# Weights laid out by the host: transposes on the chip removed, splits moved, in a four-stage hybrid kernel

### What is the reference?

```python
out @ W_o                                            # output projection, added to x, normalised
z = xf @ proj_w.T + proj_b                           # routing, 8 experts, 2 of them per token
kept_w, kept_pair = top_k(wmat, cap)                 # capacity: 1280 pairs per expert
h  = gelu(einsum('ecd,ehd->ech', xe, fc1_w) + fc1_b) # fc1_w [8, 512, 256]
oe = einsum('ech,edh->ecd', h, fc2_w) + fc2_b        # fc2_w [8, 256, 512]
sh = gelu(xf @ sh1_w.T + sh1_b) @ sh2_w.T + sh2_b    # shared expert, sh1_w [1024, 256]
```

### What does the change do?

The host gives the weights in the layout that the matmul wants. TensorE's transposes of weights and the copies behind them are gone in the rotary stage, in `project_out` of L3, in `route` of L2 and in `roomy_experts`; the splits read the loaded weight. The bias columns come in one load instead of one for each expert. The weights of the shared expert are loaded at the start of `project_out` of L2 and split there, between the batches; the first products of the shared expert stand right behind the routing product, and VectorE's first low parts of hidden values are spread over the routing.

```diff
 project_rotary
-        ahead.load(ahead.w_in[:, 0:2, :], dram["L3_attn_Wq"]...)     # and Wk, Wv, Wg_slc, Wg_swa
+        ahead.w = ahead.tile("w", [P, KC, C + 2 * NKV * HD + 2 * NH], dram["L3_attn_w"])
-                        pe.transpose(ps_w[:, k, j * P:(j + 1) * P], w_in[:, j, k * P:(k + 1) * P], net.ident[:, :])
...
-                take_weights()
 project_out
+                if shared is not None:
+                    shared.roomy.load_shared(sp)
                 ahead.start(sp)
...
-                            last = pe.transpose(w_ps[:, k, j * P:(j + 1) * P], w_in[:, j, k * P:(k + 1) * P], ...)   # layer 3
...
+                def split(g):
+                    if shared is not None:
+                        shared.take_high(act, g)
                 copy_rows(0)
                 copy_rows(1)
+                split(0)
                 copy_rows(2)
+                split(1)
...
                 copy_rows(5)
+                split(2)
                 take_root(1)
                 copy_normed(1)
                 copy_rows(6)
+                split(3)
...
+                if shared is not None:
+                    shared.take_low(dve, 0)
                 add(0)
                 measure(0)
+                if shared is not None:
+                    shared.take_low(dve, 1)
...
                     normalise(2 * i)
+                    if shared is not None and i in (1, 2):
+                        shared.take_low(dve, i + 1)
 route
-                    pe.wait_ge(z_in, 1)
-                    shared.turn_weights(pe)
                     shared.up(pe, 0)
                     shared.up(pe, 1)
+                    pe.wait_ge(z_in, 1)
...
+                if shared is not None:
+                    shared.take_high(act, 0)        # high part of the first batch, ahead of the routing's copies
...
+                if shared is not None:
+                    shared.prepare(dve)             # its low part and b2, ahead of z
                 dve.wait_ge(z_turned, 1)
...
-                if shared is not None:
-                    shared.split_weights(dve)
+                lows(2)
                 dve.wait_ge(exp_done, 1)
...
                     if n == 0:
+                        lows(3)
...
-                lows(2)
+                lows(4)
+class SharedWeights:
+    def load_shared(self, sp):                      # in Roomy
+        for h in range(2):
+            for g, to, name in ((2 * h, self.up_in[h], "sh1"), (2 * h + 1, self.down_in[h], "sh2")):
+                sp.dma_start(to[:, :, :], self.net.dram[f"L2_ffn_{name}_w"][h]).then_inc(self.shared_in[g], 16)
+    def take_high(self, act, g):
+        (high, _), full = self.group(g)
+        act.wait_ge(self.roomy.shared_in[g], 16)
+        act.activation(high, full, ACT.Copy).then_inc(self.high, 1)
+    def take_low(self, dve, g):
+        (high, low), full = self.group(g)
+        dve.wait_ge(self.high, g + 1)
+        dve.tensor_tensor(low, full, high.bitcast(F32), ALU.subtract).then_inc(self.low, 1)
 roomy_experts
-                def turn_w(e, q):
-                    ...
-                        last = pe.transpose(bank_of(e, q)[:, n * P:(n + 1) * P], src, net.ident[:, :])
-                    last.then_inc(w_turned, 1)
-                for q in range(4):
-                    turn_w(0, q)
                 turn_x(0)
+                up(0)
                 turn_x(1)
-                up(0)
                 for i in range(N_CH):
-                    if c < 4 and e + 1 < E:
-                        turn_w(e + 1, c)
                     if i + 1 < N_CH:
                         up(i + 1)
...
                 def split_w(e, q):
-                    act.wait_ge(w_turned, 4 * e + q + 1)
-                    act.activation(split_of(e, q)[0], bank_of(e, q), ACT.Copy).then_inc(w_high, 1)
+                    if q == 0:
+                        act.wait_ge(raw_in[e % 2], 32 * (e // 2 + 1))
+                        if e >= 2:
+                            act.wait_ge(h_ready, FC * PER * (e - 1))
+                    elif q == KC and e >= 2:
+                        act.wait_ge(y_ready, PER * (e - 1))
+                    (high, _), full = split_of(e, q)
+                    act.activation(high, full, ACT.Copy).then_inc(w_high, 1)
 laid_out (on the host)
+    arrays["L2_ffn_fc1_w"] = arrays["L2_ffn_fc1_w"].reshape(E, -1, KC, P).transpose(0, 3, 2, 1)
+    arrays["L2_ffn_fc2_w"] = arrays["L2_ffn_fc2_w"].reshape(E, C, -1, P).transpose(0, 3, 2, 1)
...
```

More of the change, by code:

```diff
@@ L861, in project_rotary @@
         normed = [sb(f"normed{p}", [P, TB, C]) for p in range(2)]
-        w_in, wg_in, rope = weights.w_in, weights.wg_in, weights.rope
+        w, rope = weights.w, weights.rope
         loaded = [sem(f"loaded{b}") for b in range(B)]
@@ L983, in _ @@
                 turn_x(0)
-                pe.wait_ge(w_ready, 1)
+                weights.wait(pe)
                 for n, o in enumerate(order):
@@ L1555, in out_weights, with project_out @@
     return ahead
-def project_out(net, layer, weights, ahead, to_dram):
+def project_out(net, layer, weights, ahead, to_dram, shared=None):
     nc = net.nc
@@ L1600, in _ @@
             def _(pe):
[L1601 to L1606, removed]
                 def turn_rows(b):
@@ L1779, in route_constants @@
     else:
-        ahead.w_in = ahead.room[:, 0:KC * E].rearrange("p (k e) -> p k e", k=KC)
-        ahead.load(ahead.w_in, dram["L3_ffn_gate_w"].rearrange("(k p) e -> p k e", p=P))
         bias, expert_bias = dram["L3_ffn_gate_b"], dram["L3_ffn_expert_biases"]
+    ahead.w_in = ahead.room[:, 0:KC * E].rearrange("p (k e) -> p k e", k=KC)
+    ahead.load(ahead.w_in, dram["L2_ffn_proj_w" if layer == 2 else "L3_ffn_gate_w"].rearrange("(k p) e -> p k e", p=P))
     ahead.bias_z = ahead.tile("bias_z", [P, E], bias.partition_broadcast(P))
@@ L1903, in _ @@
                 constants.wait(pe)
[L1904 to L1908, removed]
                 pe.wait_ge(w_ready, 1)
@@ L2294, in __init__ @@
         sb = lambda name, shape, dt=F32: net.sb(f"L2_roomy_{name}", shape, dt, ctx)
-        self.up_in = [sb(f"up_in{j}", [P, 4, C]) for j in range(2)]
-        self.down_in = [sb(f"down_in{j}", [P, KC, 4 * P]) for j in range(2)]
+        self.up_in = [sb(f"up_in{j}", [P, KC, 4 * P]) for j in range(2)]
+        self.down_in = [sb(f"down_in{j}", [P, 4, C]) for j in range(2)]
         self.b1, self.b2 = sb("b1", [P, E, 4]), sb("b2", [P, E, C])
@@ L2306, in signals @@
         self.listed = sem("listed")
+        self.shared_in = [sem(f"shared_in{g}") for g in range(4)]
+    def load_shared(self, sp):
+        for h in range(2):
+            for g, to, name in ((2 * h, self.up_in[h], "sh1"), (2 * h + 1, self.down_in[h], "sh2")):
+                sp.dma_start(to[:, :, :], self.net.dram[f"L2_ffn_{name}_w"][h]).then_inc(self.shared_in[g], 16)
     def gather(self, pool, t, rows, tables):
@@ L2321, in prepare @@
         for e in range(2):
-            sp.wait_ge(shared.turned, 2 * e + 2)
+            sp.wait_ge(shared.weights.low, 2 * e + 2)
             self.load(sp, e)
+        sp.dma_start(self.b1[:, :, :], net.dram["L2_ffn_fc1_b"]).then_inc(self.b_in, 16)
         for e in range(E):
-            with net.nc.allow_non_contiguous_dma(reason="bias columns"):
-                sp.dma_start(self.b1[:, e, :], net.dram["L2_ffn_fc1_b"][e].rearrange("(j p) -> p j", p=P)
-                             ).then_inc(self.b_in, 16)
             sp.dma_start(self.b2[:, e, :], net.dram["L2_ffn_fc2_b"][e].partition_broadcast(P)).then_inc(self.b_in, 16)
@@ L2335, in prepare, with __init__, group @@
                          net.x[:, b * TB:(b + 1) * TB, :]).then_inc(self.total_stored, 16)
+class SharedWeights:
+    def __init__(self, net, ctx, roomy):
+        sb = lambda name, shape: net.sb(f"L2_shared_{name}", shape, F32R, ctx)
+        self.sh1 = tuple(sb(f"w1_{part}", [P, KC, 8 * P]) for part in ("high", "low"))
+        self.sh2 = tuple(sb(f"w2_{part}", [P, 8, C]) for part in ("high", "low"))
+        self.roomy = roomy
+        self.high, self.low = net.sem("L2_shared_w_high"), net.sem("L2_shared_w_low")
+    def group(self, g):
+        h = g // 2
+        if g % 2 == 0:
+            return [part[:, :, h * 4 * P:(h + 1) * 4 * P] for part in self.sh1], self.roomy.up_in[h][:, :, :]
+        return [part[:, h * 4:(h + 1) * 4, :] for part in self.sh2], self.roomy.down_in[h][:, :, :]
+    def take_high(self, act, g):
[6 more added lines that the diff above has]
+        dve.tensor_tensor(low, full, high.bitcast(F32), ALU.subtract).then_inc(self.low, 1)
 class SharedExpert:
@@ L2345, with __init__ @@
     RING = 4
-    def __init__(self, net, ctx, roomy):
-        self.net = net
+    def __init__(self, net, ctx, weights):
+        self.net, self.weights = net, weights
         sb = lambda name, shape, dt=F32: net.sb(f"L2_shared_{name}", shape, dt, ctx)
@@ L2354, in pair @@
             return tuple(sb(f"{name}_{part}", shape, F32R) for part in ("high", "low"))
```

(61 more changed lines are left out.)

133 lines of the change are left out of this document (28 added, 105 removed).

### Where does the old version spend its time?

How to read it: one execution, slowest core, us unless ns; L and a number is a source line. 1 busy time by engine, 2 the same in 40 slices (tenths; PEclk the granted TensorE clock), 3 DMA queues, 4 the chain that set the end, 5 groups by cost and what they waited for, 6 DMA issues and landing times. The chain is left out here.

```text
span 2154.2 us, 42635 instructions
## 1 busy us (share of the span) xinstructions
PE 1936.4 (90%) x15040; PEld 1564.2 (73%) x15040; DVE 1509.7 (70%) x2932; ACT 1261.7 (59%) x2238; POOL 662.8 (31%) x656
## 2 busy tenths in 40 slices
PE   9997969999869999899995849999865999999997
PEld 8795335555658889899992325555553999999997
DVE  3447568888476767566666768888478777777775
ACT  5454437777444442555553537777420888888884
POOL 2120013333100000687871003333100455555553
PEclk9999979999989999999997969999987999999999
DMA  2000532221050000665554432222043677777773
GB/s 102 1 1 8 131 92 63 65 63 51 27 169 22 30 20 11 115 121 101 101 75 134 100 95 64 65 60 64 5 132 118 217 218 223 219 222 219 223 218 84
DMA packets 172442, 218.15 MB, mean 101 GB/s; under 512 B 33514, under 2 KB 146675, under 8 KB 172163
## 3 DMA queue, kind: packets, MB, share of 16 engines
q1 hardware_dynamic: 141954, 174.70, 26.4%
q0 software_dynamic: 30336, 41.44, 11.6%
HBM read 160.76 MB, written 54.79 MB: 100 GB/s over the span
## 5 line engine op out<-in xcount | busy, mean ns | idle before, releaser
L1448 ACT ACTIVATE L_attn_probs<-L_attn_ps_t 128x512 f32<-128x512 f32 x640 | 347.4, 595 | 64.7 <-PE L_attn_ps_t L1365 61.6
L1310 POOL TENSOR_SCALAR_AFFINE_SELECT L_attn_probs<-L_attn_probs 128x512 f32<-128x512 f32 x256 | 153.3, 634 | 391.8 <-ACT L_attn_probs L1448 391.8
L1365 PE MATMUL L_attn_ps_t<-L_attn_q,L_attn_k 98*128 98x512 bf16 (+3 forms) x1024 | 248.8, 305 | 7.0 <-ACT L_attn_probs L1448 4.3
L1346 PE MATMUL L_attn_ps_m<-L_attn_k,L_attn_q 96*128 96x384 bf16 (+2 forms) x768 | 204.8, 286 | 32.2 <-DMA L_attn_k<-L_k_parts 28.6
L2626 POOL DMA_INDIRECT out<-L_experts_result,L_moe_give x78 | 161.3, 2068 | 209.2 <-DVE L_experts_result L2798 197.3
L2644 PE MATMUL L_experts_ps_y<-L_experts_w_high,L_experts_hT_low 128*128 128x256 f32 x624 | 179.6, 288 | 0.0
L2644 PE MATMUL L_experts_ps_h<-L_experts_xT_high,L_experts_w_low 128*128 128x256 f32 x624 | 177.8, 285 | 0.0
L2646 PE MATMUL L_experts_ps_h<-L_experts_xT_low,L_experts_w_high 128*128 128x256 f32 x624 | 177.7, 285 | 0.0
L2645 PE MATMUL L_experts_ps_h<-L_experts_xT_high,L_experts_w_high 128*128 128x256 f32 x624 | 177.6, 285 | 0.0
L2646 PE MATMUL L_experts_ps_y<-L_experts_w_low,L_experts_hT_high 128*128 128x256 f32 x624 | 176.5, 283 | 0.0
L2645 PE MATMUL L_experts_ps_y<-L_experts_w_high,L_experts_hT_high 128*128 128x256 f32 x624 | 176.4, 283 | 0.0
(11 more groups left out here) (446 smaller groups left out, 5688.4 us busy)
## 6 DMA issues: line engine op xcount, KB each, us to landing
L_staged_w<-L_ffn_w SPq DMA_DIRECT2D x78, 1024.0 KB, 6.9
L_attn_q<-L_q_parts SPq DMA_DIRECT2D x64, 192.0 KB
L_attn_q<-L_q_parts SPq DMA_DIRECT2D x64, 128.0 KB
L_moe_rows<-L_wo_normed SPq DMA_DIRECT2D x16, 512.0 KB, 2.9
L_q_parts<-L_qkv_q_parts SPq DMA_DIRECT2D x32, 192.0 KB, 3.1
L_q_parts<-L_qkv_parts SPq DMA_DIRECT2D x32, 192.0 KB, 3.4
conv_x_channels<-x SPq DMA_DIRECT2D x8, 512.0 KB, 8.1
L_attn_q<-L_q_parts SPq DMA_DIRECT2D x64, 64.0 KB
```

Of the source, the lines that this page charges most:

```text
L1310: return pool.affine_select(out=block, in_=block, compare_op=ALU.is_ge, fill=0.0, base=0, pattern=columns, channel_multiplier=-1)
L1346: pe.matmul(bank[:, at:at + width], q[j][0:TOP_ROW, head, qb * P:(qb + 1) * P], k[j][0:TOP_ROW, 0:width], start=True, stop=True)
L1365: last = pe.matmul(bank[:, at:at + width], k[j][0:TOP_ROW + 2, kb * P:(kb + 1) * P], q[j][0:TOP_ROW + 2, head, kb * P:S], start=True, stop ...
L1448: act.activation(probs[j % 2][:, place[unit], :], ps_t[:, n % 2, :], ACT.Exp, scale=scale).then_inc(exped, 1)
```

### How fast was the old version?

| | before |
|---|---|
| median of 3 | 2164.27 us |
| the profiled execution's own time | 2155.98 us |
| its span | 2154.2 us |
| mean granted clock of TensorE | 0.948 |
| PE busy | 1936.4 us (90%) |
| DVE busy | 1509.7 us (70%) |
| ACT busy | 1261.7 us (59%) |
| POOL busy | 662.8 us (31%) |
| L2 experts, POOL scatters (L2896) | 80 of 1602 ns, 128.2 us |
| L2 experts, POOL gathers (L2309) | 80 of 1015 ns, 81.2 us |

### Did it help?

The edit saved 0.8% of the run time.

The changed kernel took 2146.77 us (median of 4) against 2164.48 us: ratio 0.992, 95% interval 0.9906 to 0.9935, 17.7 us less. Timed a second time it took 2151.07 against 2163.91 us, ratio 0.9941 (0.9924 to 0.9957), 12.8 us less.

| stretch, us | before, two profiles | changed, two profiles |
|---|---|---|
| all that runs ahead of project_out of L2 | 563.5, 563.0 | 561.3, 565.5 |
| project_out of L2, from its first transpose to the routing's first product | 56.1, 55.8 | 57.4, 57.1 |
| from there to the first product of the shared expert (its head) | 14.8, 15.1 | 4.8, 6.6 |
| from there to its last product (its body) | 226.1, 227.2 | 224.1, 222.5 |
| L2 experts, first gather to first scatter | 23.9, 24.3 | 26.7, 27.3 |

What follows compares the result with a forecast made beforehand. The prediction took TensorE to bound the stretches where the change acts, the shared expert and the L2 experts. Its terms summed as 13 + 2 + 9.5 + 2 + 3 - 2.5 = 27 us, so 2137 us, range 2125 to 2150.

Steps and rivals of the forecast that it cites:

- the earlier start: Route of L2: shared expert's first product can begin at about 624.8 us instead of 634.3 us, 9.5 us gained.
- the spread low parts: Route of L2: VectorE's low parts spread over the routing take away some of TensorE's early waits, 2 us gained.
- What was added: project_out of L2: four splits of 1.23 us on VectorE, first and probably second hidden, the others costing about 2.5 us.
- 13 us for 112 transposes inside the loop: L2 experts: weight transposes on TensorE, taken at 0.116 us each, go, 13 us gained.
- 2 us at the stage's start: L2 experts: transposes and splits that stood ahead of the first product go, about 2 us gained.
- L3 was put at 3 us: Rotary stage and project_out of L3 lose a few copies, four small loads and transposes at their heads, 3 us gained.
- The forecast's adverse case: Experts at GpSimd's pace, earlier start lost to VectorE's routing, splits lengthen project_out: 2173 us; slower by over 0.3%, chance 0.02.

Runs made afterwards that it cites:

- the other start: Changed kernel with 16 unread identity transposes ahead of the L2 experts' first product and the second chunk transposed and split before it; ratio to before 0.9926.

### Why was the prediction right in direction and too large in size?

The forecast was 27 us less, 2137 us with a range of 2125 to 2150; measured were 17.7 us less, at 2146.77 us, and in a second timing 12.8 us less, at 2151.07 us. That the first time lies in the range is in part luck: nothing came of 15 of the 27 us, and the prediction gave no reason for the upper end that left room for that.

The main cause of the gain is the head of the shared expert in L2's route. The host's layout and the splits in project_out let its first product start 4.8 us after the routing's first one, in place of 14.8 us, and from the routing's first product to the shared expert's last it took 228.9 us in place of 240.8. The gain forecast for these two terms, the earlier start and the spread low parts, was 9.5 + 2 = 11.5 us; 11.9 and 13.3 us were measured in two pairs of profiles, whose spans differ by 11.2 and 11.0 us. With the splits of the shared weights put back into route, and no transposes, the first product came 9.8 us after the routing's, so about half is the early split and half the missing transposes. The spreading of VectorE's low parts, forecast at 2 us, was worth 1.2 us in the trace when it was undone alone.

What was added was right in sign and too large: project_out of L2, which now holds the four splits, grew by 1.3 us, forecast 2.5. VectorE's first split fell into its idle time, as forecast.

The step that failed is the experts of L2. The prediction booked 13 us for 112 transposes inside the loop and 2 us at the stage's start as time by which the stage would get shorter, because TensorE bounded it; the stage took 278.2 us in place of 276.0. The price of the transposes on TensorE was about right: with 72 of GpSimd's 80 gathers left out the kernel with transposes needs 251.4 us from first to last scatter and the one without 240.2, 11.2 us less. But with all gathers it took 252.1 us before and 251.5 after, and putting the transposes back into the changed kernel left its time at a ratio to before of 0.9927, against 0.992 without them. The step from TensorE's work to the stage's time was wrong. TensorE did bound the stage before (no gap in 150 us, and leaving out the gathers changed nothing, ratio 1.0002), but the next bound lay just under it. GpSimd gathers the tokens and scatters the results. Between first and last scatter it has 70 gathers of 1.015 us and 79 scatters of 1.602 us, each with 0.3 us behind it: 70 x 1.315 + 79 x 1.902 = 242 us against the 252 measured. So at most 10 of the 13 us were to be had.

The change then raised that bound. The low part of a weight is now taken from two tensors in SBUF, where it had been PSUM and SBUF, and the mean scatter grew from 1.602 to 1.661 us, the gather from 1.015 to 1.032: 70 x 1.332 + 79 x 1.961 = 248 us, against 251.5 measured, and TensorE, which had not waited for a gathered token in the middle of the stage before, now waited 7.0 us for them. With 24 of the 32 subtractions left out the scatter fell to 1.621 us and the stretch to 248.2 us; with the subtractions reading PSUM, and the transposes back, the scatter took 1.603 us. The Trainium skill, page SBUF — State Buffer, section Who interferes with whom, says that a VectorE instruction with two SBUF inputs contends with a GpSimd instruction that reads SBUF. The trace agrees in direction if the scatter is such an instruction (it takes its row numbers from a tensor in SBUF), which no run here shows by itself; the lengths just given are the size here.

The start lost 2.8 us instead of gaining 2. The products began earlier but at the lower clock level, 0.21 us apart, behind 4 transposes in place of 24, and the second chunk was transposed behind the first chunk's products; the granted clock of the first 40 us fell from 0.91 to 0.83. Sixteen idle transposes and the old order gave a granted clock of 0.92 and brought the first scatter 4.0 us forward. The stage kept 2.0 us of that, and the whole time showed none of it (ratio 0.9926); where the other 2.0 us went is not settled.

L3 was put at 3 us for the copies, loads and transposes that its rotary stage and project_out lose. From the last scatter of L2 to the first product of the rotary projection it went from 23.0 to 22.6 us; project_out went from 45.4 and 46.4 to 44.4 and 45.0 us. Neither stands out of the difference between executions.

The forecast's adverse case had named the bound, the experts at the pace of GpSimd's scatters and gathers, with the profile's 209 us of busy time as its measure. That sum leaves out the 0.3 us behind each of 160 instructions, 48 us, which makes 257 of the stage's 276 us. Adding it would have shown the bound just under TensorE's.

Confirmed by its cure: with 16 token buffers, 8 result buffers and the other start the stage took 267.9 us in place of 278.6, and the kernel 2141.17 us where the changed one, timed beside it, took 2151.07. The eight gathers that moved ahead of the first scatter shortened GpSimd's chain, and TensorE had no gap in the middle of the stage again: from first to last scatter it took 240.5 and 241.2 us, against 240.2 with the gathers left out.

### What carries over to other kernels?

Before a saving is booked on the engine that bounds a stage, work out the next engine's chain as count times (duration plus the gap behind each instruction), not as its busy time; the saving ends where that chain begins. An engine that issues indirect transfers one tile at a time can be full at 80% busy (GpSimd here, 40.8 of 50 us). When instructions are taken away, look at what they did on the side: here they ran ahead of a stage's first products and held the granted clock up (0.91 against 0.83), and they left an operand in PSUM.

### What did the runs show of the hardware that was not expected?

- In the experts of L2, GpSimd's scatter of 128 rows of 1 KB took 1.55 us at least and 1.59 to 1.68 on average in the runs, its gather 0.94 at least and 1.01 to 1.03 on average (runs with all 80), and 0.30 us passed between two of them even when nothing was waited for.
- With 32 subtractions of 0.68 us on VectorE that read two operands in SBUF, 80 scatters on GpSimd took 132.9 us together; with one operand in PSUM 128.2, and with 24 of the 32 left out 129.7.
- With 16 idle transposes ahead, the first products of the stage stood 0.12 us apart and began 3.0 us later behind the first gather, and the first scatter came 4.0 us sooner than with products 0.21 us apart (the second chunk was split earlier too).
- Code that is the same in two executions differed by up to 4.9 us in one stage (the route of L3 took 77.0 and 81.9 us in two profiles of the changed kernel).
